# Convolution and delta biases added in PSUM by products, the mixer's elementwise steps 512 columns wide, and a new order of the steps

### What does this kernel compute?

```python
def mamba(x):                      # per token, D_MODEL 128, D_INNER 256, D_STATE 16, D_CONV 4, DT_RANK 64
    x, z = split(x @ in_proj_w)
    x = silu(conv_b + sum_k conv_w[:, k] * x[t - 3 + k])         # causal convolution
    dt_low, B, C = split(x @ x_proj_w)                           # 64 + 16 + 16
    dt = softplus(dt_low @ dt_proj_w + dt_bias)
    h = exp(dt * A) * h + dt * B * x;  y = sum_n h * C + D * x    # scan over the tokens
    return (y * silu(z)) @ out_proj_w

x = x + 0.5 * moe_ffn(layernorm(x))     # 8 experts, top 2, hidden 512, gelu, then a layernorm with gamma, beta
x = x + mamba(layernorm(x))
x = x + 0.5 * moe_ffn(layernorm(x))
```

### Which lines change?

The bias of the convolution enters PSUM by one matmul for each half (bias as a weight of 33 rows, of which rows 0 and 32 hold the bias's high and low part, times a column of ones), and the bias of delta by a 97th row of the `dt_proj` weight against a row of ones. So tanh, absolute value, Relu and u need no operand for each half and are one instruction of 512 columns each; u is made as twice its value, with the factor 0.5 put into `x_proj`'s weights, `keep`, `D` and the last product. Relu of delta goes from VectorE to ScalarE. The table of orders is laid anew for all engines; one more product of unit 2 (drive) is done by GpSimd, `a_setup` of ScalarE stands just before the first softplus instead of in pass 0. Some small buffers share memory with others.

```diff
@@ sync
-            for i, vec in enumerate((conv_b, dt_b, d_par)):
-                sync.dma_start(rows[NB1 + H * i:NB1 + H * i + H, :], vec.rearrange("(h p) -> h p", p=P)).then_inc(ld_vec, 16)
+            sync.dma_start(rows[NB1:ROWS, :], d_par.rearrange("(h p) -> h p", p=P)).then_inc(ld_vec, 16)
...
+            for at in (0, 32):
+                sync.dma_start(conv_in[at:at + 1, :], conv_b.rearrange("(a c) -> a c", a=1)).then_inc(ld_in, 16)
...
+            sync.dma_start(dtw_sb[R + 2 * NS:, :], dt_b.rearrange("(a c) -> a c", a=1)).then_inc(ld_mix, 16)
@@ gpsimd
+            def halve():
+
+                pool.wait_ge(ld_mix, 80)
+                g_.tensor_scalar(xp_sb[:, :, :], xp_sb[:, :, :], 0.5, None, ALU.mult).then_inc(halved, 1)
+                g_.tensor_scalar(half_keep[:, :], keep_sb[:, :], 0.5, None, ALU.mult).then_inc(halved, 1)
@@ vector, mix_setup
+                for at in (0, 32):
+                    last = v.tensor_copy(conv_bias[at:at + 1, :], conv_in[at:at + 1, :])
+                last.then_inc(conv_split, 1)
+                dve.wait_ge(conv_split, 1)
+                low_ = conv_bias[32:33, :]
+                v.tensor_tensor(low_, conv_in[32:33, :], low_.bitcast(F32), ALU.subtract).then_inc(conv_split, 1)
@@ vector, silu
                 dve.wait_ge(x_tanh, u + 1)
-                v.tensor_scalar(tanh_x[:, :, :], tanh_x[:, :, :], 0.5, 0.5, ALU.mult, ALU.add).then_inc(x_sigmoid, 1)
...
-                dve.wait_ge(x_sigmoid, u + 1)
-                for h in range(H):
-                    last = v.scalar_tensor_tensor(u_sb[:, h, :], p_mix[:, h * W:h * W + W], convb_col[:, h:h + 1],
-                                                  tanh_x[:, h, :], ALU.add, ALU.mult)
-                last.then_inc(u_made, 1)
+                v.scalar_tensor_tensor(flat(u_sb[:, :, :]), flat(tanh_x[:, :, :]), 1.0, p_mix[:, 0:H * W], ALU.add,
+                                       ALU.mult).then_inc(u_made, 1)
@@ vector, relu_dt
-            def relu_dt(u):
-                dve.wait_ge(dt_abs, u + 1)
-                for h in range(H):
-                    last = v.tensor_scalar(dt_of(u)[:, h, :], p_mix[:, h * W:h * W + W], dtb_col[:, h:h + 1], 0.0,
-                                           ALU.add, ALU.max)
-                last.then_inc(dt_relu, 1)
@@ scalar, silu, read_dt, relu_dt
-                for h in range(H):
-                    last = s.activation(tanh_x[:, h, :], p_mix[:, h * W:h * W + W], ACT.Tanh, scale=0.5,
-                                        bias=half_b[:, h:h + 1])
-                last.then_inc(x_tanh, 1)
+                s.activation(flat(tanh_x[:, :, :]), p_mix[:, 0:H * W], ACT.Tanh, scale=0.5).then_inc(x_tanh, 1)
...
-                for h in range(H):
-                    last = s.activation(sp_r[:, h, :], p_mix[:, h * W:h * W + W], ACT.Abs, bias=dtb_col[:, h:h + 1])
-                last.then_inc(dt_abs, 1)
+                s.activation(flat(sp_r[:, :, :]), p_mix[:, 0:H * W], ACT.Abs).then_inc(dt_abs, 1)
...
-                for h in range(H):
-                    last = s.activation(dt_of(u)[:, h, :], p_mix[:, h * W:h * W + W], ACT.Relu, bias=dtb_col[:, h:h + 1])
-                last.then_inc(dt_relu, 1)
+                s.activation(dt_of(u), p_mix[:, 0:H * W].rearrange("p (h t) -> p h t", h=H), ACT.Relu).then_inc(dt_relu, 1)
@@ tensor, in_x
                 for h in range(H):
                     cut = slice(h * P, h * P + P)
+                    t_.matmul(p_mix[:, h * W:h * W + W], conv_bias[:, cut], one_r[0:33, :].to_broadcast([33, W]), start=True,
+                              stop=False)
                     for k in range(KC):
                         last = three(p_mix[:, h * W:h * W + W], wx_hi[:, k, cut], wx_lo[:, k, cut], xm_s[:, 0, k:k + W],
-                                     xm_s[:, 1, k:k + W], k == 0, k == KC - 1)
+                                     xm_s[:, 1, k:k + W], False, k == KC - 1)
@@ tensor, dt_proj
-                    last = t_.matmul(p_mix[:, h * W:h * W + W], dtw_sb[:, h * P:h * P + P], dt_low[:, :],
+                    last = t_.matmul(p_mix[:, h * W:h * W + W], dtw_sb[:, h * P:h * P + P], xdbl[:, :],
                                      start=True, stop=True)
@@ the orders: ScalarE around unit 3, before and after (all other orders are laid anew likewise)
-fold 2 5, fold 2 6, silu 3, fold 2 7, fold 2 8, fold 2 9, fade 1, fold 2 10, fade 2, dt_read 3, sp_tanh 3, sp_exp 3,
-fold 2 11, squares 3, fold 2 12, z_silu, fold 2 13, fold 2 14, fold 2 15, decay 0 2, decay 0 1, decay 0 0, decay 0
+3, fold 2 4, fold 2 5, fold 2 6, m_turn 3, fold 2 7, fold 2 8, silu 3, fold 2 9, scale_u, fold 2 10, fold 2 11,
+dt_read 3, sp_tanh 3, sp_exp 3, fold 2 12, squares 3, relu 3, fold 2 13, fade 2, z_silu, decay 0 1, fold 2 14, fold
```

More of the change, by code:

```diff
@@ L55 @@
[L55 to L69, removed]
@@ L76 @@
[L76 to L85, removed]
@@ L107 @@
[L107 to L110, removed]
-fold 0 11, fold 0 12, low 1, fold 0 13, fold 0 14, fold 0 15, gate 2 3, dt_read 1, ratio 1, gate 2 4, softplus 1,
@@ L112 @@
-suffix 1, drive 1 0, drive 1 1, gate 2 5, fold 1 0, fold 1 1, gate 2 6, fold 1 2, fold 1 3, gate 2 7, out_norm 2,
-drive 1 5, gate 3 0, fold 1 4, out_apply 2, m_norm 2, fold 1 5, m_apply 2, fade 1, m_split 2, drive 1 3, drive 1 4,
-fold 1 6, fold 1 7, silu 2, fold 1 8, fold 1 9, gate 3 1, low 2, fold 1 10, fold 1 11, drive 1 6, gate 3 2, fold 1
-12, dt_read 2, ratio 2, gate 3 3, fold 1 13, gate 3 4, softplus 2, drive 2 2, suffix 2, drive 2 1, drive 2 0, fold 1
-14, fold 1 15, gate 3 5, gate 3 6, fold 2 0, gate 3 7, out_norm 3, fold 2 1, out_apply 3, m_norm 3, fold 2 2, fold 2
@@ L117 @@
-3, m_apply 3, m_split 3, fold 2 4, drive 2 3, fold 2 5, drive 2 4, fold 2 6, silu 3, fold 2 7, fold 2 8, low 3, fade
-2, fold 2 9, drive 2 5, join 1, fold 2 10, ratio 3, dt_read 3, fold 2 11, softplus 3, fold 2 12, z_silu, fold 2 13,
-fold 2 14, drive 3 1, fold 2 15, drive 3 0, drive 4 1, join 2, drive 4 2, scan 0 2, scan 0 1, carry 2, scan 0 0,
-carry 1, carry 0, drive 4 0, seen 0 0, drive 3 3, seen 0 1, seen 0 2, scan 0 3, carry 3, seen 0 3, scan 1 0, y_gate
-0, seen 1 0, m_add 0, pre_norm 2, pre_apply 2, scan 1 1, scan 1 2, drive 4 3, seen 1 2, seen 1 1, scan 1 3,
@@ new lines @@
+3, w2 0 4, w2 0 5, w1 0 6 0, w1 0 6 1, logits 1, w1 0 6 2, w1 0 6 3, w1 0 7 0, w1 0 7 1, w1 0 7 2, w1 0 7 3, w1 1 0
+0, w2 0 6, w2 0 7, turn_cw 1, w1 1 0 1, w1 1 0 2, w1 1 0 3, w1 1 1 0, w1 2 0 0, w1 1 1 1, w1 2 0 1, w1 1 1 2, w1 1 1
+3, w1 2 0 2, w1 1 2 0, base 1, w2 1 0, m_turn 0, w1 1 2 1, turn_cw 2, w1 1 2 2, w1 1 2 3, w1 1 3 0, in_x 0, w1 2 0
+3, w1 1 3 1, base 2, w1 1 3 2, x_proj 0, w1 1 3 3, w1 1 4 0, dt_proj 0, w2 1 1, w2 1 2, w2 2 0, w1 1 4 1, w1 1 4 2,
+w1 1 4 3, w1 1 5 0, w1 1 5 1, w1 1 5 2, w1 1 5 3, w1 1 6 0, turn_cw 3, w1 1 6 1, w2 1 3, w2 1 4, w1 2 1 0, w2 1 5,
@@ new lines @@
+w1 2 1 1, w1 2 1 2, w1 2 1 3, w1 2 2 0, w1 2 2 1, w1 1 6 2, w1 2 2 2, w1 1 6 3, w1 1 7 0, w1 1 7 1, w1 1 7 2, w1 1 7
+3, w2 1 6, w2 1 7, w1 2 2 3, w2 2 1, w1 2 3 0, w1 2 3 1, w1 2 3 2, w1 2 3 3, w1 2 4 0, m_turn 1, w1 2 4 1, w1 2 4 2,
+w1 2 4 3, in_x 1, w2 2 2, x_proj 1, w1 2 5 0, base 3, dt_proj 1, w2 2 3, w2 2 4, w1 2 5 1, w1 2 5 2, w1 2 5 3, w1 2
+6 0, w1 2 6 1, w1 2 6 2, w1 2 6 3, w1 3 0 0, w1 2 7 0, w1 3 0 1, w1 2 7 1, w1 3 0 2, w1 3 0 3, w1 2 7 2, w1 2 7 3,
+w2 2 5, w2 2 6, w2 2 7, w1 3 1 0, w2 3 0, w1 3 1 1, w1 3 1 2, w1 3 1 3, w1 3 2 0, w1 3 2 1, w1 3 2 2, w1 3 2 3, w1 3
@@ new lines @@
+3 0, w1 3 3 1, w1 3 3 2, w1 3 3 3, w1 3 4 0, m_turn 2, w1 3 4 1, w1 3 4 2, w1 3 4 3, in_x 2, w2 3 1, x_proj 2,
+dt_proj 2, w2 3 2, w2 3 3, w2 3 4, w1 3 5 0, w1 3 5 1, w1 3 5 2, w1 3 5 3, w1 3 6 0, w1 3 6 1, w1 3 6 2, w1 3 6 3,
+w1 3 7 0, w1 3 7 1, w1 3 7 2, w1 3 7 3, w2 3 5, w2 3 6, w2 3 7, heat 0, heat 1, heat 2, m_turn 3, in_x 3, x_proj 3,
+dt_proj 3, heat 3, heat 4, heat 5, heat 6, in_z, heat 7, ysum 0 0, heat 8, ysum 0 1, heat 9, ysum 0 2, ysum 0 3,
+heat 10, out_proj 0, ysum 1 0, turn_x 4, w1 4 0 0, logits 2, w1 4 0 1, w1 4 0 2, ysum 1 1, w1 4 0 3, w1 4 1 0, w1 4
@@ new lines @@
+1 1, w1 4 1 2, w1 4 1 3, w1 4 2 0, w1 4 2 1, w1 4 2 2, w1 4 2 3, w1 4 3 0, w1 4 3 1, w1 4 3 2, w1 4 3 3, w1 4 4 0,
+w1 4 4 1, w1 4 4 2, w2 4 0, ysum 1 2, ysum 1 3, w2 4 1, turn_cw 4, w1 4 4 3, out_proj 1, base 4, w2 4 2, w2 4 3, w2
+4 4, turn_x 5, w1 4 5 0, w1 4 5 1, w1 4 5 2, w1 4 5 3, logits 3, w1 5 0 0, w1 5 0 1, w1 4 6 0, w1 5 0 2, w1 4 6 1,
+w1 4 6 2, w1 4 6 3, w1 4 7 0, w1 4 7 1, w1 4 7 2, w1 4 7 3, w2 4 5, w1 5 0 3, w2 4 6, w2 4 7, turn_cw 5, w1 5 1 0,
+w1 5 1 1, w1 5 1 2, w1 5 1 3, w2 5 0, base 5, w1 5 2 0, w2 5 1, w1 5 2 1, w1 5 2 2, w1 5 2 3, w1 5 3 0, w1 5 3 1, w1
@@ new lines @@
+5 3 2, w1 5 3 3, w2 5 2, w1 5 4 0, w1 5 4 1, w1 5 4 2, w1 5 4 3, w2 5 3, w1 5 5 0, w1 5 5 1, w1 5 5 2, w2 5 4, w1 5
+5 3, w1 5 6 0, w1 5 6 1, w1 5 6 2, w2 5 5, w1 5 6 3, w1 5 7 0, w1 5 7 1, w1 5 7 2, w1 5 7 3, w2 5 6, w2 5 7""",
+    "act": """
+split 0, split 1, turn_x 0, split 2, split 3, route_top 0, w1 0 0 0, w1 0 0 1, w1 0 0 2, w1 0 0 3, w1 0 1 0, split
```

(67 more changed lines are left out.)

95 lines of the change are left out of this document (37 added, 58 removed).

### Where does the old version spend its time?

How to read it: one execution, slowest core, us unless ns; L and a number is a source line. 1 busy time by engine, 2 the same in 40 slices (tenths; PEclk the granted TensorE clock), 3 DMA queues, 4 the chain that set the end, 5 groups by cost and what they waited for, 6 DMA issues and landing times. The chain is left out here.

```text
span 260.9 us, 4643 instructions; the slowest of 8 cores (255.8 to 260.9 us)
## 1 busy us (share of the span) xinstructions
PE 217.2 (83%) x1479; PEld 191.7 (73%) x1479; DVE 196.2 (75%) x578; ACT 191.7 (73%) x454; POOL 39.2 (15%) x59
## 2 busy tenths in 40 slices
PE   6699999999979898698798798765209878999992
...
DVE  1668956424799969699869989878999989965412
ACT  2594796658999898996897986459799269619660
...
PEclk9999999999999999889799979888755999999999
...
GB/s 143 228 265 236 50 4 0 3 0 87 241 2 4 1 3 11 244 73 3 0 1 18 259 54 0 3 1 70 339 60 106 75 0 3 1 0 4 10 3 10
DMA packets 11796, 17.03 MB, mean 65 GB/s; under 512 B 1806, under 2 KB 7932, under 8 KB 11772
## 3 DMA queue, kind: packets, MB, share of 16 engines
...
q10 hardware_dynamic: 192, 0.28, 0.3%
...
## 5 line engine op out<-in xcount | busy, mean ns | idle before, releaser
L966 ACT ACTIVATE hid<-work,cols 128x256 f32<-128x256 f32 (+1 forms) x192 | 70.0, 442 | 18.9 <-PE work L1079 12.5
L1160 PE MATMUL work<-w,hid 128*128 128x128 f32 x640 | 78.1, 277 | 0.6 <-DVE acc L724 0.5
L1160 PEld LDWEIGHTS work<-w,hid 128*128 128x128 f32 x640 | 74.5, 192 | 2.5 <-issue 1.0
L1077 PE MATMUL work<-x_hi,w_hi 128*128 128x256 f32 x128 | 43.1, 336 | 8.4 <-ACT hid L966 6.3
L1033 ACT ACTIVATE p_y<-after,a_neg 128x256 f32<-128x256 f32 x96 | 40.7, 465 | 12.3 <-DVE drive L854 11.8
L1078 PE MATMUL work<-x_lo,w_hi 128*128 128x256 f32 x128 | 38.6, 302 | 0.0
L1079 PE MATMUL work<-x_hi,w_lo 128*128 128x256 f32 x128 | 38.5, 301 | 0.0
L854 DVE SCALAR_TENSOR_TENSOR drive<-p_y,drive 128x256 f32<-128x256 f32 x96 | 35.8, 418 | 2.9 <-ACT p_y L1033 2.7
L724 DVE SCALAR_TENSOR_TENSOR acc<-work,cw,acc 128x128 f32<-128x128 f32 x80 | 24.7, 345 | 16.2 <-PE work L1160 14.6
L1077 PEld LDWEIGHTS work<-x_hi,w_hi 128*128 128x128 f32 x128 | 26.8, 209 | 11.9 <-ACT hid L966 7.9
L443 POOL TENSOR_TENSOR drive<-dtu,bc 128x512 f32<-128x512 f32 x10 | 17.7, 1797 | 68.5 <-DMA bc<-bc_scratch 23.7
...
## 6 DMA issues: line engine op xcount, KB each, us to landing
...
```

Source lines behind the costliest of these rows:

```text
L966: s.activation(hid_part(f, e, m), bank(("w1", f, e, m))[:, 0:P * PASSES[f][1]], ACT.Gelu, bias=b1_col[:, e * M + m:e * M + m + 1]).then_in ...
L1077: t_.matmul(dst, hi_w, hi_x, start=first, stop=False)
L1160: last = t_.matmul(bank(step)[:, j * D:j * D + D], hid_part(f, e, m)[:, j * P:j * P + P], w2[:, e, m, :], start=m == 0, stop=m == M - 1)
```

### How fast was the old version?

| | us |
|---|---|
| time, median of 3 runs | 262.82 (261.7 to 266.31) |
| the profiled execution's own time | 262.81 |
| its span (first to last instruction, slowest core) | 260.9 |
| spans of the 8 cores | 255.8 to 260.9 |
| TensorE busy, 1479 matmuls | 217.2 (83%) |
| VectorE busy | 196.2 (75%) |
| ScalarE busy | 191.7 (73%) |
| GpSimd busy | 39.2 (15%) |
| one product of 128x1024 on VectorE, first operand `dtu`, mean | 1.42 |
| one table load of ScalarE, mean (24 in all) | 1.28 |

### What did the forecast say?

TensorE bounds the kernel to about 50 us, then no engine alone until the scan. Units 1 and 2 1.7, unit 3's chain 2.0, moved product 0.7, less 0.7 for other matmuls: 3.7 us gained, 259.1 us, range 255.0 to 263.0.

### Faster or slower?

Run time went up by 1.7%.

| | before | changed |
|---|---|---|
| time, median | 262.26 us (4 runs) | 267.64 us (4 runs) |
| ratio, 95% interval | | 1.0174 (1.0118 to 1.0229) |
| span, median of the 8 cores | 257.2 us | 263.2 us |
| VectorE busy, slowest core | 196.2 us | 193.0 us |
| ScalarE busy, slowest core | 191.7 us | 188.9 us |

The kernel got slower by 1.7%, though VectorE and ScalarE are busy for less time than before.

The account below looks back on a forecast made before the run.

Parts of the forecast that it names:

- The new orders have no price in the rows; I count nothing for them: New tables of step order on all engines: counted as nothing in the sum.
- the lower clock for a TensorE left waiting: Rival: worse-fitting orders and delayed units 0 to 2 leave TensorE waiting, clocked lower; about 268.5 us, chance 0.09.
- Splitting the bias adds three short steps on VectorE under a TensorE-bound stretch: Before about 50 us, where TensorE bounds: three short VectorE steps, no cost counted.
- The prices of the wide steps: 512-column steps in each unit: u 684 ns on VectorE; tanh, absolute value and Relu 573 ns each on ScalarE.
- The second half of the chain term: Unit 3: 0.36 (absolute value) and 0.95 us (Relu) saved, after 0.36 (tanh) and 0.70 (u); less matmuls, about 2.0.
- For units 1 and 2 I take half of 1.66 us: Units 1 and 2: half of VectorE's 1.66 us a unit from u and Relu shortens the path, 1.7 us in all.
- The bias products: Two more TensorE matmuls a unit at 0.12 us each: 0.24 us a unit, 1 us in all.
- With half the moved product, 0.7 us: One product of 1.42 us moves from VectorE to GpSimd; half, 0.7 us, counted as gain.

### Why was the prediction wrong?

The forecast was 259.1 us (255.0 to 263.0), a gain of 3.7 us. Measured were 267.64 us, ratio 1.0174 (1.0118 to 1.0229): slower. The main cause of the measured outcome is the new order of the steps, which the forecast counted as nothing. With the old instructions in the new order the kernel took 1.0206 of its time before (1.0145 to 1.0266); with the new instructions in the old order 1.0059 (1.0004 to 1.0115). So the order made about two thirds of the loss. The instructions made the rest: even in the old order they cost 1.5 us where the forecast expected a gain.

**"The new orders have no price in the rows; I count nothing for them" failed.** The order cost at two places:

- The fourth pass of the first feed-forward part took 38.7 us instead of 36.3 (40.2 with the old instructions in the new order, 36.0 with the new ones in the old). The new order lays 17 fold steps (those that collapse 256 tokens of the mixer into one state column) into this pass where the old one has 13, and all eight cores do 34 fold instructions in it on ScalarE and on VectorE, not 26. ScalarE was busy in it for 35.2 us instead of 32.7, and TensorE waited 2.8 and 3.0 us for two of VectorE's gates. With the gates moved ahead and two folds moved behind the last one, the pass took 37.6 us and the time behind it grew by more (8.9 us instead of 7.3 to the last input product). One product moved from GpSimd back to VectorE left the pass at 38.7 us. With 13 folds in it the pass took 36.0 and 36.3 us, with 17 it took 37.4 to 40.2 in the seven kernels that have them. But no run put all four back with the rest of the new order kept, so it is not shown that they are the whole of it.
- Two warming steps (matmuls whose result nobody uses) ahead of the mixer's last input product had been moved behind it. TensorE was idle for 0.7 us and 1.1 us around the transposition ahead of the product, after 3.1 us of idle time before the warming steps, and most of the product then ran at the lower clock: 5.5 us instead of 3.1. With the steps back it took 3.6 us; the run's total, 1.0159 (1.0059 to 1.0260), was too wide to show it. Among the rivals this had been named, the lower clock for a TensorE left waiting, with its time, 268.5 us, and the chance of over 2% slower was put at 0.09.

**"Splitting the bias adds three short steps on VectorE under a TensorE-bound stretch", priced at nothing, failed as well.** The three steps take 1.0 us and stand ahead of something that TensorE waits for, in either order. In the changed kernel that is the last low half of x: TensorE waited 0.73 us, on six of eight cores its clock then stood at the lower level, 1.2 GHz, for some microseconds, and the first pass ended 1.5 us later. With the new instructions in the old order it is a gate: TensorE waited 1.0 us, the clock stayed up, and the pass ended 0.8 us later. With the old instructions in the new order there was no wait and the pass took 43.2 us (43.8 before). With the three steps moved later and the warming steps restored it took 43.6 us and the ratio was 1.0088 (1.0054 to 1.0122), half of the loss; how much of this is the split and how much the warming steps is not resolved.

**The prices of the wide steps were right within 5%.** u was put at 684 ns and took 687; tanh and absolute value were put at 573 and took 598 and 581. From the end of the input product to u, the last unit's chain went from 2.4 to 1.4 us, where 0.36 + 0.70 = 1.06 us was forecast.

**The second half of the chain term, 0.36 for the absolute value and 0.95 for Relu before softplus's end, did not come.** From u to delta times u it took 10.4 us before, 10.2 changed, and 10.5 with the new instructions in the old order. Relu was no link of that chain: on core 0 of the kernel before, VectorE did it from 176.4 to 177.3 us while ScalarE did softplus's tanh from 176.5 to 177.1. With the new instructions in the old order VectorE was busy for 9.0 us of this stretch instead of 9.5, and the stretch was no shorter.

**"For units 1 and 2 I take half of 1.66 us" failed too.** With the new instructions in the old order VectorE was busy 31.1 us instead of 34.2 in the fourth pass (the same core of each), and the pass took 36.0 instead of 36.3. VectorE and ScalarE hand the folds back and forth, and TensorE, ScalarE and VectorE are each busy for about 31 to 34 of 36 us; time taken from one of them turned into its idle time.

**The bias products were mis-sized: 0.12 us each was forecast, and a product adds 0.39.** With 33 rows it stood 209 ns behind the matmul before it and 303 ns ahead of the next, 0.51 us where 0.12 passes between two matmuls of 128 rows. Over 128 rows, mostly zeros, the two intervals were 118 and 108 ns. So eight products took 8 x 0.39 = 3.1 us of TensorE's time, not 1.0; 8 x (0.51 - 0.23) = 2.3 us of that came from the row count alone. The Trainium skill, "TensorEngine Tiling (Array Packing)", section Key Properties, says that a change of tiling mode drains TensorE. The measured intervals around a 33-row matmul among matmuls of 128 rows would fit that sentence, though these traces show the time only, and neither the drain nor a change of mode. What the products cost in the total was not resolved: without them the ratio was 1.0125 (1.0031 to 1.0220), over 128 rows 1.0121 (1.0058 to 1.0185).

**"With half the moved product, 0.7 us" was not resolved.** With the product back on VectorE, and the split steps later and the warming steps restored in both kernels, the ratio was 1.0111 (1.0065 to 1.0156) against 1.0088: 0.6 us in the direction of the forecast, within the noise. What the forecast left out is that GpSimd and VectorE slow each other: on VectorE a product that takes 1.23 us alone took 2.25 beside one of GpSimd's, and a scan step of 0.68 us 1.7, and GpSimd's products of 1.3 us took up to 2.4. The Trainium skill, "SBUF — State Buffer", section Who interferes with whom, says that a VectorE instruction with two SBUF inputs contends with a GpSimd instruction that reads SBUF, and that the lock on the shared ports is exclusive; the longer times agree.
